# Query stage with the 64-column operand held stationary, two heads side by side

**Trace summary.** One profiled execution on the slowest core, in us unless ns is written; L12 is line 12 of the kernel. 1 busy time (PEld: TensorE's weight loads), 2 busy tenths in 40 slices (PEclk: granted clock), 3 DMA queues, 4 the chain that ended last, 5 costly groups with the idle time before them and its releaser, 6 DMA issues. The chain is left out here.

```text
span 1697.7 us, 26809 instructions
## 1 busy us (share of the span) xinstructions
PE 1595.9 (94%) x9548; PEld 1302.1 (77%) x9548; DVE 1125.0 (66%) x1880; ACT 829.1 (49%) x1394; POOL 312.9 (18%) x164
## 2 busy tenths in 40 slices
PE   7988999989999989999899998998999999997988
PEld 6976888868888777888688887887788788785433
DVE  4126776776776678777777776557766566647887
ACT  2124545453545456666657565335555555333353
POOL 0600500002400007000000001543333344340000
PEclk9998999999999999999999999999999999998999
DMA  8611423323323223122122222434454454321543
GB/s 330 215 38 49 156 82 95 100 71 128 102 76 105 72 78 124 66 75 75 49 64 81 65 85 87 156 105 136 158 199 162 149 188 145 100 86 50 160 116 121
DMA packets 65554, 191.00 MB, mean 113 GB/s; under 512 B 7232, under 2 KB 11456, under 8 KB 64704
## 3 DMA queue, kind: packets, MB, share of 16 engines
q1 hardware_dynamic: 65472, 189.89, 34.2%
HBM read 170.98 MB, written 18.87 MB: 112 GB/s over the span
## 5 line engine op out<-in xcount | busy, mean ns | idle before, releaser
L66 PE MATMUL bank<-xa_kn,xa_pt_hi 128*128 128x256 f32 x1024 | 301.9, 295 | 0.0
L68 PE MATMUL bank<-xa_kn,xa_pt_lo 128*128 128x256 f32 x1024 | 290.3, 284 | 0.0
L67 PE MATMUL bank<-xa_kn,xa_pt_hi 128*128 128x256 f32 x1024 | 290.2, 283 | 0.0
L934 DVE TENSOR_TENSOR xa_pt_lo<-bank,xa_pt_hi 128x512 fp32r<-128x512 f32 x256 | 173.7, 689 | 109.8 <-ACT xa_pt_hi L790 105.6
L790 ACT CAST xa_pt_hi<-bank 128x512 fp32r<-128x512 f32 x256 | 147.5, 592 | 143.9 <-PE bank L627 142.5
L66 PEld LDWEIGHTS bank<-xa_kn,xa_pt_hi 128*128 128x128 f32 x1024 | 195.8, 191 | 14.9 <-issue 11.2
L67 PEld LDWEIGHTS bank<-xa_kn,xa_pt_hi 128*128 128x128 f32 x1024 | 196.3, 192 | 4.0
L68 PEld LDWEIGHTS bank<-xa_kn,xa_pt_lo 128*128 128x128 f32 x1024 | 195.7, 191 | 0.0
L786 ACT CAST xa_kr_hi<-bank 128x512 fp32r<-128x512 f32 x128 | 75.1, 587 | 218.1 <-PE bank L68 218.1
L1136 POOL TENSOR_TENSOR op_w_lo<-op_w,op_w_hi 128x1024 fp32r<-128x1024 f32 x32 | 78.2, 2449 | 490.0 <-ACT op_w_hi L1111 490.0
L917 DVE TENSOR_SCALAR_CACHE_REDUCE xa_probs<-bank 128x512 f32<-128x512 f32 x256 | 165.4, 684 | 2.4 <-PE bank L655 2.4
(11 more groups left out here) (158 smaller groups left out, 3250.3 us busy)
## 6 DMA issues: line engine op xcount, KB each, us to landing
xa_w_tile<-in_ffn SPq DMA_DIRECT2D x96, 512.0 KB, 3.6
sa_w<-in_wqkv SPq DMA_DIRECT2D x48, 512.0 KB, 5.2
sa_f_raw<-in_ffn SPq DMA_DIRECT2D x32, 512.0 KB, 4.3
ml_w<-ffn SPq DMA_DIRECT2D x64, 256.0 KB, 2.7
qp_wlat<-in_wlat SPq DMA_DIRECT2D x16, 576.0 KB, 6.0
qp_wq<-in_wq SPq DMA_DIRECT2D x16, 512.0 KB, 4.7
rope_kv<-in_ctx SPq DMA_DIRECT2D x4, 2048.0 KB, 10.4
xa_wkv<-in_wkv SPq DMA_DIRECT2D x32, 256.0 KB, 2.6
```

Of the source, the lines that this page charges most:

```text
L66: pe.matmul(out, w_hi, m_hi, start=first, stop=False)
L67: pe.matmul(out, w_hi, m_lo, start=False, stop=False)
L68: return pe.matmul(out, w_lo, m_hi, start=False, stop=last)
L934: dve.tensor_tensor(pt_lo[:, rows, :], t_bank[c % 2][:, :].rearrange("p (t s) -> p t s", s=S), pt_hi[:, rows, :].bitcast(F32), ALU.subtrac ...
```

**Starting point.**

- median time: 1697.29 us
- the profiled execution's own time, its span: 1699.46 us, 1697.7 us
- TensorE matmul busy, the whole span: 1595.9 us (94%)
- VectorE, ScalarE, GpSimd busy: 66%, 49%, 18%
- 20 to 40 us: TensorE busy, DMA share: 19.55 us, 0.75
- 60 to 80 us: 20.00 us, 0.44
- 100 to 120 us: 18.60 us, 0.00
- first and last copy of a pair's queries start: 34.5 us, 123.7 us

**Task.**

```python
H, K, D_C, D_CQ, R = (16, 128, 256, 768, 64)
q_hk = (hidden_q @ Wq.T).reshape(b, s, H, K)
q_big = jnp.einsum('bshk,hkq->bshq', q_hk, w_kc_q)
...
q_r = jnp.einsum('bshq,hqr->bhsr', q_big, W_qr)
k_r = jnp.einsum('bld,hdr->bhlr', kv_rope, W_kr)
scores = jnp.einsum('bhsr,bhlr->bhsl', q_r, k_r)
attn = jax.nn.softmax(scores, axis=-1)
...
```

**Patch.** The mixes and folds swap their operands: the 64 columns of a head are stationary and 128 (mix) or 512 (fold) columns stream. Head i of the pair writes partitions 64 i to 64 i + 63 of the bank, and the matmuls of the two heads alternate. The results come out turned, so each is copied to SBUF and turned back by TensorE transposes: one for a mix, eight for the folds of a pair. Fold buffers are doubled, mixes and folds are started a pair earlier, and turns are put between halves of the queries. ScalarE's slices of the token turning can be given in parts.

```diff
@@ -303,13 +303,15 @@
             return [sb(f"{name}{u}", shape, dt) for u in range(2)]
 
         wq, wlat = two("wq", [P, 2, D]), two("wlat", [P, 2, CQ, K + R])
-        mix = sb("mix", [P, 2 * R])
-        fold_hi, fold_lo = sb("fold_hi", [P, DT, 2 * R], F32R), sb("fold_lo", [P, DT, 2 * R], F32R)
+        mix_t, mix, fold_t = sb("mix_t", [P, K]), sb("mix", [P, 2 * R]), sb("fold_t", [P, D])
+        fold_hi, fold_lo = two("fold_hi", [P, DT, 2 * R], F32R), two("fold_lo", [P, DT, 2 * R], F32R)
         q_bank, mix_bank, fold_bank = [mem.bank[0], mem.bank[4]], mem.bank[1], mem.bank[2:4]
 
         wq_in, wl_in = [[mem.sem(f"qp_{n}{u}") for u in range(2)] for n in ("wq_in", "wl_in")]
-        mix_summed, mix_ready = mem.sem("qp_mix_summed"), mem.sem("qp_mix_ready")
-        fold_summed, fold_hi_ready, fold_lo_ready = [mem.sem(f"qp_fold_{n}") for n in ("summed", "hi", "lo")]
+        mix_summed, mix_out = mem.sem("qp_mix_summed"), mem.sem("qp_mix_out")
+        mix_turned, mix_ready = mem.sem("qp_mix_turned"), mem.sem("qp_mix_ready")
+        fold_summed, fold_out, fold_turned = [mem.sem(f"qp_fold_{n}") for n in ("summed", "out", "turned")]
+        fold_hi_ready, fold_lo_ready = mem.sem("qp_fold_hi"), mem.sem("qp_fold_lo")
         q_summed, q_ready = mem.sem("qp_q_summed"), mem.sem("qp_q_ready")
 
         context_banks, context_from = mem.bank[5:8], 3
@@ -364,11 +366,15 @@
                     pe.wait_ge(wl_in[u], 32 * (p // 2) + 32)
                     if p >= 1:
                         pe.wait_ge(mix_ready, p)
-                    for i in range(2):
-                        for c in range(CQ):
-                            mm = pe.matmul(mix_bank[:, i * R:(i + 1) * R], wlat[u][:, i, c, 0:K],
-                                           wlat[u][:, i, c, K:K + R], start=(c == 0), stop=(c == CQ - 1))
+                    for c in range(CQ):
+                        for i in range(2):
+                            mm = pe.matmul(mix_bank[i * R:(i + 1) * R, 0:K], wlat[u][:, i, c, K:K + R],
+                                           wlat[u][:, i, c, 0:K], start=(c == 0), stop=(c == CQ - 1))
                     mm.then_inc(mix_summed, 1)
+
+                def turn_mix(p):
+                    pe.wait_ge(mix_out, p + 1)
+                    pe.transpose(mix_bank[:, K:K + 2 * R], mix_t[:, :], mem.ident[:, :]).then_inc(mix_turned, 1)
 
                 def folds(p):
 
@@ -377,54 +383,78 @@
                     pe.wait_ge(mix_ready, p + 1)
                     if p >= 1:
                         pe.wait_ge(fold_lo_ready, FB * p)
-                    for c in range(DT):
+                    for f in range(FB):
                         for i in range(2):
-                            col = (c % 4) * 2 * R + i * R
-                            mm = pe.matmul(fold_bank[c // 4][:, col:col + R], wq[u][:, i, c * P:(c + 1) * P],
-                                           mix[:, i * R:(i + 1) * R], start=True, stop=True)
-                        if c % 4 == 3:
-                            mm.then_inc(fold_summed, 1)
-
-                def queries(p):
-
-                    pe.wait_ge(fold_lo_ready, FB * p + FB)
+                            mm = pe.matmul(fold_bank[f][i * R:(i + 1) * R, :], mix[:, i * R:(i + 1) * R],
+                                           wq[u][:, i, f * W:(f + 1) * W], start=True, stop=True)
+                        mm.then_inc(fold_summed, 1)
+
+                def turn_folds(p):
+                    for f in range(FB):
+                        pe.wait_ge(fold_out, FB * p + f + 1)
+                        for k in range(4):
+                            c = 4 * f + k
+                            mm = pe.transpose(fold_bank[f][:, k * 2 * R:(k + 1) * 2 * R],
+                                              fold_t[:, c * P:(c + 1) * P], mem.ident[:, :])
+                        mm.then_inc(fold_turned, 1)
+
+                def queries(p, slices):
+
                     if p >= 2:
                         pe.wait_ge(q_ready, p - 1)
-                    for c in range(DT):
+                    for c in slices:
+                        pe.wait_ge(fold_lo_ready, FB * p + c // 4 + 1)
                         if p == 0:
                             pe.wait_ge(turn.lo_ready, DT + c + 1)
-                        mm = product(pe, q_bank[p % 2][:, :], fold_hi[:, c, :], fold_lo[:, c, :],
+                        mm = product(pe, q_bank[p % 2][:, :], fold_hi[p % 2][:, c, :], fold_lo[p % 2][:, c, :],
                                      xt_hi[:, c, :], xt_lo[:, c, :], c == 0, c == DT - 1)
-                    return mm
-
+                    if c == DT - 1:
+                        mm.then_inc(q_summed, 1)
+
+                pe.wait_ge(id_in, 16)
                 mixes(0)
-                pe.wait_ge(id_in, 16)
-                for c in range(DT):
+                for c in range(DT // 2):
+                    turn.slice_(pe, 0, c)
+                turn_mix(0)
+                for c in range(DT // 2, DT):
                     turn.slice_(pe, 0, c)
                 folds(0)
-                for c in range(DT):
+                mixes(1)
+                for c in range(DT // 2):
                     turn.slice_(pe, 1, c)
-                queries(0).then_inc(q_summed, 1)
-                mixes(1)
+                turn_folds(0)
+                turn_mix(1)
+                for c in range(DT // 2, DT):
+                    turn.slice_(pe, 1, c)
                 folds(1)
-                for p in range(1, NP):
+                for p in range(NP):
+                    if p + 2 < NP:
+                        mixes(p + 2)
+                    queries(p, range(DT // 2))
+                    if p + 2 < NP:
+                        turn_mix(p + 2)
                     if p + 1 < NP:
-                        mixes(p + 1)
-                    queries(p).then_inc(q_summed, 1)
+                        turn_folds(p + 1)
                     if p == context_from:
                         pe.wait_ge(rope.ready, LQ)
                     if 0 <= p - context_from < LQ:
                         for c in range(2):
                             context.tensor(pe, 0, 2 * (p - context_from) + c, context_banks)
-                    if p + 1 < NP:
-                        folds(p + 1)
+                    queries(p, range(DT // 2, DT))
+                    if p + 2 < NP:
+                        folds(p + 2)
 
             @block.scalar
             def _(act):
-                def fold_out(p):
+                def fold_copied(p):
                     for f in range(FB):
                         act.wait_ge(fold_summed, FB * p + f + 1)
-                        act.copy(fold_hi[:, 4 * f:4 * f + 4, :],
+                        act.copy(fold_t[:, f * W:(f + 1) * W], fold_bank[f][:, :]).then_inc(fold_out, 1)
+
+                def folds_hi(p):
+                    for f in range(FB):
+                        act.wait_ge(fold_turned, FB * p + f + 1)
+                        act.copy(fold_hi[p % 2][:, 4 * f:4 * f + 4, :],
                                  fold_bank[f][:, :].rearrange("p (c r) -> p c r", c=4)).then_inc(fold_hi_ready, 1)
 
                 def queries_out(p):
@@ -435,48 +465,61 @@
                 norm.scalar(act, 0)
                 norm.scalar(act, 1)
                 turn.scalar(act, 0)
-                fold_out(0)
-                turn.scalar(act, 1)
-                queries_out(0)
-                fold_out(1)
-                for p in range(1, NP):
-                    queries_out(p)
+                fold_copied(0)
+                turn.scalar(act, 1, range(DT // 2))
+                folds_hi(0)
+                turn.scalar(act, 1, range(DT // 2, DT))
+                for p in range(NP):
+                    if p + 1 < NP:
+                        fold_copied(p + 1)
+                        folds_hi(p + 1)
                     if 0 <= p - context_from < LQ:
                         for c in range(2):
                             context.scalar(act, 0, 2 * (p - context_from) + c, context_banks)
-                    if p + 1 < NP:
-                        fold_out(p + 1)
+                    queries_out(p)
 
             @block.vector
             def _(dve):
-                def mix_out(p):
+                def mix_copied(p):
                     dve.wait_ge(mix_summed, p + 1)
+                    dve.tensor_copy(mix_t[:, :], mix_bank[:, 0:K]).then_inc(mix_out, 1)
+
+                def mix_done(p):
+                    dve.wait_ge(mix_turned, p + 1)
                     if p >= 1:
                         dve.wait_ge(fold_summed, FB * p)
-                    dve.tensor_copy(mix[:, :], mix_bank[:, 0:2 * R]).then_inc(mix_ready, 1)
-
-                def fold_out(p):
+                    dve.tensor_copy(mix[:, :], mix_bank[:, K:K + 2 * R]).then_inc(mix_ready, 1)
+
+                def folds_lo(p):
                     for f in range(FB):
                         dve.wait_ge(fold_hi_ready, FB * p + f + 1)
```

(34 more changed lines are left out.)

**Predicted.** TensorE was taken to limit the query stage, with only mixes and folds, 6.2 us a pair, able to shrink. Saving 1.5 us a pair, 12 us over eight, partly waited away, 11 us was taken off: 1686 us, range 1677 to 1702.

**Effect.** Change in run time: -0.93%.

The changed kernel takes 1680.79 us, the median of 5 runs (1679.71 to 1684.93), against 1698.04 us for the kernel before on the same chips (5 runs, 1692.32 to 1700.35). The ratio is 0.9907, with an interval of 0.9887 to 0.9926. The profiled execution after the change is the slowest of its five; three of them took 1679.71 to 1680.79 us.

The account below looks back on a forecast made before the run.

Parts of the forecast that it names:

- The main cause: Mixes and folds: two heads on the two halves of the columns overlap, less perfectly than on halves of the rows.
- The price of a streamed product: Folds: a float32 record streaming 512 columns costs about 0.44 us by distance of starts; eight in turn make 3.5 us.
- the forecast of no gain in mixes and folds, and of 1704 us: Strongest opposing case: column halves do not overlap, mixes and folds cost the same, transposes add about 1 us a pair.
- 5 slots: Folds of a pair: imperfect overlap, two ordered records per float32 matmul, gives 5 slots of 0.44 us, 2.2 us.
- The overlap on the halves of the rows: Basis for the overlap: two heads' matmuls on the two row halves take 0.23 us, as long as one.
- The turns: Nine transposes a pair, at the context's 0.11 us each, give back 1.0 us of the saving.
- The pair: Query stage: a pair costs 1.5 us less after the turns, 12 us over eight pairs.
- The wait for the rotated context: Middle of pair 3: TensorE arrives near 68 to 70 us, context is rotated only at 70.7 us, so some is waited away.
- the early part: Query stage before the rotated context at 70.7 us: does not pass on the whole gain per pair.
- The end of the stage: Last folds no longer precede the last queries with a 1.4 us wait; stage ends near 112 us instead of 124.

**Why the prediction was right.**

The forecast was 1686 us, in a range of 1677 to 1702; the kernel takes 1680.79 us against 1698.04. The direction and the main cause were right, the gain was put too low.

- **The main cause.** With the heads on the two halves of the output partitions, which the forecast calls the halves of the columns, two float32 products run at the same time: their records start 0.006 to 0.007 us apart, and the next two 0.43 to 0.48 us later. The folds of a pair fell from 3.52 to 1.77 us and the mixes from 2.66 to 1.41 us. With both heads of pairs 1 to 7 on one half and as many instructions, folds took 3.48 us and mixes 2.72 us, and the kernel took 1700.73 us, so the whole gain was gone. (In the mixes that kernel also had one head after the other; with that order alone, on two halves, mixes took 2.34 us and the kernel 1685.51 us.) The swap of operands by itself brings nothing (3.48 us for 3.52, 2.72 for 2.66): it makes room for the second head, and its turns have to be paid for. Of the folds of the kernel with one half only the start partition of the output was changed, and they went from 1.77 to 3.48 us.
- **The price of a streamed product** was worked out as 0.44 us for a float32 record of 512 columns. It is 0.43 us: eight one after the other took 3.48 us. The working behind it was looser than its result: it added 0.21 us for the longer record, where its own two lengths, 0.627 and 0.39 us, differ by 0.24. The 0.627 was a mean that some slow records had raised; the median of the same records is 0.592 us, which gives 0.20. Had nothing overlapped, the forecast of no gain in mixes and folds, and of 1704 us, would have been near; the kernel with one half is that case but for its first pair, at 1700.73 us. That forecast of 1704 us lay outside the stated range, which ended at 1702.
- **The overlap was undersized: the term that missed.** The forecast had the two records of each float32 product hinder the pairing and gave the folds 5 slots, 2.2 us, and the mixes 1.5 us. The fifth slot was the author's estimate; no row and no run shows it. Measured are 4 slots, 1.77 us, and 1.41 us. The two records of a product did not hinder it: the eight fold records start as four pairs (72.622 and 72.628 us, and so on to 73.960 and 73.967). The order of the heads mattered little over so few: with all products of head 0 placed before those of head 1, the eight records still started in four pairs 0.013 us apart, and the folds still took 1.77 us. The overlap on the halves of the rows, from which the forecast reasoned, is in the trace before the change: the two matmuls of the row at 138.64 us in the earlier trace rows start at 138.640 and 138.643 us, 0.23 us after the two at 138.41, while single ones (128*128, 512 columns) start 0.23 us apart too (137.30 and 137.53 us).
- **The turns**, nine transposes, were put at 1.0 us a pair and take 0.98 us.
- **The pair.** A gain of 1.5 us was forecast, 1.9 us was measured (12.62 to 10.72 us). Over eight pairs that is 15 us for 12: some 3 us of the 5 between the forecast and the result. The rest is not placed.
- **The wait for the rotated context did not come.** It was forecast that the faster TensorE would reach it too early. This step missed: the faster first folds also let the loads behind them be issued 2.7 us earlier (at 23.14 us, 25.80 before), the context was ready at 68.17 us and not 70.7, and TensorE came at 68.90 us. But other waits took its place that the forecast had not named: 3.38 us at 14 to 17 us for the copy of the first mix, which has to be turned, and 2.30 us at 40 us for the weights of pair 3, followed by a fall of the granted clock (0.62 from 44 to 48 us). The queries of pair 0 ended near 38.2 us, not 34.5, behind mixes and folds that the new order puts ahead of them, and those of pair 3 near 72.6 us, no earlier than before. But by then one more pair had its mixes and folds done. That the early part came out near the forecast is in part luck, as one wait was taken for others. The 2.30 us are no fixed price of the change either: with the heads one after the other and the loads in the same order, the folds of pair 0 took 2.30 us and not 3.47, and no wait of this kind came. Whether the slower folds caused the wait was not tested.
- **The end of the stage.** Before, the last queries waited 1.40 us for the last folds and began at the lower clock, 0.43 us apart (granted clock 0.57 from 116 to 120 us). After the change the last folds lie before the queries of the pair ahead, and neither is seen; the stage ends at 109 us instead of 124, where 112 had been forecast. With that order alone, and the old operands, the kernel took 1702.1 us (ratio to before 1.0013, 0.9986 to 1.0039), so the order alone is no cause of the gain.

Also open was how the gain divides. With the folds swapped and the mixes as before, the kernel took 1686.26 us: by the time, the folds bring most of the 17 us and the mixes the last 5.5. By the pair it is the other way round: a pair with context took 12.62 us before, 12.01 with the folds alone and 10.72 with both, so the folds, which pay for eight turns, bring 0.61 us and the mixes, which pay for one, 1.29. The rest of what the folds brought came at the start and the end of the stage. With the new order and the old operands, the folds of pair 0 ran at half the later pace, in 6.7 us; swapped, in the kernel with the old mixes, they took 1.86 us. Why the clock rises where it does in the first 25 us was not settled; it differed between kernels (in the changed one the same folds took 3.47 us), and it was not tested by itself.

**What to carry to other kernels.**

Where a product has 64 columns on one side, make those the stationary side and give two such products different halves of the output partitions, if the turning back costs less than is saved (here 0.98 us against 3.0 us): two float32 products then ran here in the time of one (the folds of a pair in 1.77 us, 3.48 on one half). Alternate the two products instruction by instruction in long sums: the mixes, 12 records a head, took 1.41 us alternating and 2.34 us in turn, the folds, 4 records a head, 1.77 us either way. Price float32 products by the distance between starts in the trace, and after speeding up a first stage look at the loads that it reaches too early.

**What the hardware showed that was not expected.**

- **Records of the second head start ahead of earlier ones of the first.** With the heads one after the other, four records of head 0 followed by four of head 1 started in pairs 0.013 us apart; of 12 followed by 12, the middle eight went at double pace (from 0.109 to about 0.055 us a record). From these starts a reach of about four records can be estimated, for one kernel. With both heads on one half the eight fold records started 0.43 to 0.48 us apart, none together. The theory that TensorE looks a few instructions ahead for the other half is the author's reading of these two runs; they show the starts and not the cause. The end was still told in order, as far as one case shows: the record that carries the signal of head 1's first product started 0.86 us before the last one (72.438 and 73.296 us), but the copy that waits for it began only at 73.93 us, with all of them done. The starts, however, are not in program order: the record that carries this signal is the sixth of the eight by program order and the fourth to start.
- **Streaming 64 columns cost as much here as streaming 128.** A record with 128 columns stationary and 64 streamed costs 0.11 us (3.52 / 32 in the folds and 2.66 / 24 in the mixes before the change). With 64 stationary and 128 streamed it is 0.109 us on one half, and 1.41 / 24 = 0.059 us when the records alternate between the halves. Records that stream 512 columns go from 0.43 to 0.22 us. That is why the swap by itself brought nothing.
- **The clock column did not tell the pace at the start of the program.** Before the change it shows 1.00 from 12 to 24 us, yet the mixes and folds there run at half their later pace (mixes in 5.2 us and folds in 6.7, against 2.66 and 3.52). With the new order and the old operands, mixes took 5.09 us at 40 us with a granted clock of 0.50. What held the pace down where the column shows 1.00 was not tested. Timeline and table by stretch before the change:

```profile
9.29 5.38 PE L369 MATMUL bank<-qp_wlat 128*128 128x64 f32 x24 [9.29 <-DMA qp_wlat<-in_wlat]
14.46 1.92 PE L185 MATMUL bank<-ident,heads 128*128 128x128 f32 x8
...
18.84 6.93 PE L383 MATMUL bank<-qp_mix,qp_wq 128*128 128x64 f32 x32
25.57 3.37 PE L185 MATMUL bank<-ident,heads 128*128 128x128 f32 x16
```

```profile
12.00:16.00 4.00, 4.00 (x21) 1.00 1.03 420
16.00:20.00 4.00, 3.30 (x16) 1.00 1.02 411
20.00:24.00 4.00, 4.00 (x21) 1.00 0.47 190
```
